# A two-FFN attention kernel: the order of the work between the last attention step and the second FFN's routed pairs

### Which function is being tuned?

```python
x = x + 0.5 * ffn(layernorm(x))       # first block
x = x + attention(layernorm(x))       # 16 heads of 8, causal, position bias
x = x + 0.5 * ffn(layernorm(x))       # second block, same weights
# ffn(h), h of 4096 rows x 128:
gates  = softmax(h @ router_w)                        # 14 routed experts
top_v, top_i = top_k(gates, 2)                        # normalized to sum 1
routed = sum over the 2 chosen of gate * silu(rms(h) * rw @ W1) @ W2      # 128 -> 256 -> 128
shared = sum over 2 more experts, for every row
return routed + shared
```

### What was edited?

- **Roots on DVE.** `half_norms` and its two breaks in POOL's scatters go, and with them two waits in `keep_pace` at moves 24 and 26. DVE computes the roots of batch 3 itself, for all eight tiles at once (`row_scales`, `root`: an integer first guess and three Newton steps, each instruction followed by a drain), after the second half's statistics, and then normalizes both chunks.
- **Second group chosen in three pieces.** `choose_tiles` takes scaled logits, maxima and indices for some tiles: 0 to 7 of group 1 after attention's step (3, 4) of the last batch, 8 to 11 after the logits of chunk 6, 12 to 15 after those of chunk 7. `choose(1, 4)` then makes the masks. Chunk 7's logits go to another bank.
- **Four units.** `SHARED_OF` of the second block falls from 8 to 4; 28 units run behind the pairs. On PE the units stand ahead of the chunks' transposes, one behind their logits.
- **The first weights ahead.** `pair_weights` of pairs 0 to 2 stands between `link(0)` and `link(2)`, that of pair 3 between `place(1, 3)` and `place(1, 4)`.
- PE enters the pairs after `cho` of both groups instead of `pos`. DVE adds the only early shared sum between `choose(1, 4)` and `place(1, 0)`.

In the first block the same instructions remain in the same order.

```diff
-SHARED_OF = (NH * CHUNKS // 2, 2 * NH)
+SHARED_OF = (NH * CHUNKS // 2, NH)
...
-LAST_NORM_AT = (19, 20)
+PACED = 19
+LATER_CHOOSE = {(3, 4): (0, BT, 2)}
+WEIGHTS_EARLY = 3
...
+        def ps_lg(f, c):
+
+            return ps_t[0] if f and c == CHUNKS - 1 else ps_l
...
-                elif f and move < LAST_NORM_AT[0]:
+                elif f and move < PACED:
                     pool.wait_ge(s_pv, 2 + (BATCH * UNITS - 1) * NS + SCATTER_STEP + move // 2)
-                elif f and move == 24:
-                    pool.wait_ge(o.xt, len(LAST_CHUNKS))
-                elif f and move == 26:
...
-            def half_norms(half):
-
-                pool.wait_ge(ffn[1].mv, BATCH + half)
-                powers((BATCH - 1) * BT + half * BT // 2, BT // 2, True)
-                pool.drain().then_inc(ffn[1].rr, 1)
 
             ffn_norms(1, range(BATCH - 1))
-            scatter(1, 0, 0, LAST_NORM_AT[0])
-            half_norms(0)
-            scatter(1, 0, *LAST_NORM_AT)
-            half_norms(1)
-            scatter(1, 0, LAST_NORM_AT[1])
-            scatter(1, 1)
+            for r in range(GROUPS):
+                scatter(1, r)
             for r in range(GROUPS):
                 gather(1, r)
 
...
+            def root(dst, arg, tmp):
+
+
+                nc.vector.tensor_scalar(dst.bitcast(I32), arg.bitcast(I32), -0.5, float(0x5f3759df),
+                                        ALU.mult, ALU.add)
+                dve.drain()
+                for _ in range(3):
+                    nc.vector.tensor_tensor(tmp, arg, dst, ALU.mult)
+                    dve.drain()
+                    nc.vector.scalar_tensor_tensor(tmp, tmp, -0.5, dst, ALU.mult, ALU.mult)
+                    dve.drain()
+                    nc.vector.scalar_tensor_tensor(dst, tmp, 1.5, dst, ALU.add, ALU.mult)
+                    dve.drain()
+
+            def row_scales(t0, n):
+
+                v = slice(t0, t0 + n)
+                arg, res, tmp = (roots[:, i, :, 0:n] for i in range(3))
+                nc.vector.tensor_scalar(arg[:, 0, :], mv[:, v, 1], 1.0 + RMS_EPS, RMS_EPS * LN_EPS,
+                                        ALU.mult, ALU.add)
+                nc.vector.tensor_scalar(arg[:, 1, :], mv[:, v, 1], LN_EPS, None, ALU.add)
+                dve.drain()
+                root(res, arg, tmp)
+                nc.vector.tensor_copy(rr[:, v], res[:, 0, :])
+                nc.vector.tensor_tensor(tmp[:, 0, :], arg[:, 0, :], res[:, 0, :], ALU.mult)
+                dve.drain()
+                nc.vector.tensor_tensor(inv_rms[:, v], tmp[:, 0, :], res[:, 1, :], ALU.mult)
+                dve.drain()
+
             def chunk_normed(f, c):
...
+                def choose_tiles(first, end, chunks):
+
+                    tiles = slice(first, end)
+                    dve.wait_ge(o.lg, chunks)
+                    nc.vector.tensor_tensor(
+                        lg[:, tiles, :],
+                        ps_lg(f, GC + chunks - 1).rearrange("p (r t e) -> p r t e", r=GROUPS, t=GT
+                                                            )[:, 1, tiles, 0:E_ROUTED],
+                        inv_rms[:, GT + first:GT + end].unsqueeze(2).to_broadcast(
+                            [P, end - first, E_ROUTED]), ALU.mult)
+                    dve.drain()
+                    for t in range(first, end):
+                        nc.vector.max(mx8[:, t, :], lg[:, t, :])
+                    dve.drain()
+                    for t in range(first, end):
+                        nc.vector.max_index(ix8[:, t, :], mx8[:, t, :], lg[:, t, :])
+
...
                     link(0)
+                    for q in range(WEIGHTS_EARLY):
+                        pair_weights(q)
                     link(2)
                     dve.drain()
                     statistics(TILES - BT // 2, BT // 2, TILES - BT // 2, mv)
-                    dve.drain().then_inc(o.mv, 1)
-                    chunk_normed(f, LAST_CHUNKS[0])
-                    chunk_normed(f, LAST_CHUNKS[1])
+                    dve.drain()
+                    row_scales(TILES - BT, BT)
+                    for c in LAST_CHUNKS:
+                        chunk_normed(f, c)
+                    choose_tiles(BT, BT + CT, 3)
+                    choose_tiles(BT + CT, GT, 4)
+                    choose(1, 4)
                     add_shared(0, NH)
-                for n in range(SHARED_FIRST if f else 0, shared):
-                    for part in range(5):
-                        if n == CHOOSE_AT[f][part]:
...
-                add_shared(shared // NH - 1, shared)
-                if f:
+                    for q in range(WEIGHTS_EARLY, WEIGHTS):
+                        pair_weights(q)
                     place(1, 4)
-
...
+                        if (g, s) in LATER_CHOOSE:
+                            choose_tiles(*LATER_CHOOSE[g, s])
...
 
                     link(0)
                     hidden(0, xT[0])
+                    link(1)
                     hidden(1, xT[0])
-                    link(1)
-                    shared_unit(0)
                     link(2)
-                    shared_unit(1)
-                    for i, c in enumerate(LAST_CHUNKS):
+                    for n in range(shared - 1):
+                        shared_unit(n)
+                    for c in LAST_CHUNKS:
                         transposes(f, c)
+                    for c in LAST_CHUNKS:
                         logits(f, c)
-                        for n in range(2 + 2 * i, 4 + 2 * i):
-                            shared_unit(n)
+                    shared_unit(shared - 1)
+                    ranks(f, 1)
                 else:
                     for n in range(2):
                         hidden(n, xT[n // NH])
@@ -1709,10 +1759,10 @@
                         if c > GC:
...
-                pe.wait_ge(o.pos, GROUPS)
+                pe.wait_ge(o.cho, GROUPS)
```

More of the change, by code:

```diff
@@ L305, in build @@
         inv_rms = sb("inv_rms", [P, TILES])
+        roots = sb("roots", [P, 3, 2, GT])
         xT2 = [sb(f"xT{i}", [P, CHUNK]) for i in range(2)]
@@ L1282, in add_shared, with pair_weights @@
                                                    rows, ALU.mult, ALU.add).then_inc(o.acc, 1)
+                def pair_weights(q):
+                    r, k = q // PAIRS, q % PAIRS
+                    both = dve.value_load(pair_e[r][0:1, k:k + 1], min_val=0, max_val=EXPERTS * E_ROUTED - 1)
+                    es = both % EXPERTS, both // EXPERTS
+                    if q >= WEIGHTS or f == 0:
+                        dve.wait_ge(o.used, RING + shared + q - WEIGHTS + 1)
+                    for a in range(2):
+                        last = nc.vector.tensor_copy(w12c[q % WEIGHTS][:, a:a + 1, :],
+                                                     w12[:, bass.ds(es[a], 1), :])
+                    last.then_inc(o.w1, 1)
                 if f == 0:
@@ L1336, in run_ffn @@
-                for q in range(WEIGHTS - 1):
-                    pair_weights(q)
+                if f == 0:
+                    for n in range(shared):
+                        for part in range(5):
+                            if n == CHOOSE_AT[part]:
+                                choose(1, part)
+                        if n in PLACE_AT:
+                            place(1, PLACE_AT.index(n))
+                        if n == SCALE_FROM:
+                            dve.wait_ge(s_wrt, 48)
+                        if n >= SCALE_FROM:
+                            scale_weights(range(2 * (n - SCALE_FROM), min(2 * (n - SCALE_FROM + 1), E_ROUTED)))
+                        if n % NH == 0 and n // NH > 0:
+                            add_shared(n // NH - 1, (n // NH) * NH)
+                    add_shared(shared // NH - 1, shared)
+                    for q in range(WEIGHTS):
+                        pair_weights(q)
@@ L1576, in _ @@
             steps(BATCH - 1, LAST_STEPS, USES_LAST, True)
-            run_ffn(1, choose, place)
+            run_ffn(1, choose, place, choose_tiles)
         @block.tensor
@@ L1711, in run_ffn @@
                     logits(f, CHUNKS - 1)
-                for n in range(SHARED_FIRST if f else 0, shared):
-                    shared_unit(n)
-                    if n == RANKS_AT[f]:
-                        ranks(f, 1)
+                    for n in range(shared):
+                        shared_unit(n)
+                        if n == RANKS_AT:
+                            ranks(f, 1)
                 def pair_transposes(q):
```

60 lines of the change are left out of this document (24 added, 36 removed).

### What does the profiler show before the change?

How to read it: one execution, slowest core, us unless ns; L and a number is a source line. 1 busy time by engine, 2 the same in 40 slices (tenths; PEclk the granted TensorE clock), 3 DMA queues, 4 the chain that set the end, 5 groups by cost and what they waited for, 6 DMA issues and landing times.

```text
span 1026.9 us, 19583 instructions
## 1 busy us (share of the span) xinstructions
PE 908.2 (88%) x6961; PEld 566.6 (55%) x6961; DVE 651.7 (63%) x1663; ACT 507.7 (49%) x824; POOL 400.9 (39%) x479
## 2 busy tenths in 40 slices
PE   3595979888888999999999999999999885999893
PEld 3465979755333444543444445445453354999772
DVE  5763324537895778887788877887868327335322
ACT  1142646422254566555655565656656632656430
POOL 6666545554650400002201014017400566645564
PEclk9698989999698999999999999999999987999996
DMA  9712546355120132400423102404000102556432
GB/s 281 229 53 88 165 124 172 97 164 121 41 48 5 54 79 48 95 4 3 129 50 67 31 1 92 88 5 91 4 3 1 36 27 73 171 153 171 121 81 58
DMA packets 84260, 85.36 MB, mean 83 GB/s; under 512 B 11732, under 2 KB 73444, under 8 KB 81700
## 3 DMA queue, kind: packets, MB, share of 16 engines
q1 hardware_dynamic: 50842, 55.08, 20.4%
q0 software_dynamic: 8192, 16.79, 5.7%
q10 hardware_dynamic: 25132, 12.26, 4.1%
HBM read 52.48 MB, written 37.45 MB: 88 GB/s over the span
## 4 chain that ended last, share of the span: by engine, by line
PE 48%; DMA 22%; DVE 10%; issue 8%; POOL 5%; POOLq 3%; ACT 2%; DVEq 2%; SPq 0%
PE banks L1845 10%; PE banks L1815 9%; PE banks L1828 9%; DMA region_c<-sorted_y,pos 9%; DMA region_a<-sorted_y,pos 5%; DMA region_b<-sorted_y,pos 4%; PE banks L1734 4%; PE banks L1746 4%; DVE nmax L1399 3%; PE banks L1831 2%; PE banks L1818 2%; POOL sorted_x L798 2%; ACT work L1062 2%; DMA m_scr<-mp 1%; DVE nmax_late_keys L1399 1%
## 5 line engine op out<-in xcount | busy, mean ns | idle before, releaser
L1062 ACT ACTIVATE work<-banks 128x1024 f32<-128x1024 f32 (+3 forms) x384 | 300.6, 812 | 217.0 <-PE banks L1831 165.2
L1399 DVE TENSOR_REDUCE nmax<-banks 128x1 f32<-128x512 f32 (+3 forms) x432 | 271.5, 665 | 59.7 <-PE banks L1818 32.0
L1815 PE MATMUL banks<-ks,qs 75*128 75x512 bf16 (+3 forms) x576 | 178.2, 340 | 11.6 <-DVE nmax L1399 6.5
L1828 PE MATMUL banks<-qs,ks 78*128 78x512 bf16 (+3 forms) x576 | 156.0, 333 | 9.2 <-DMA qs<-m_scr 6.0
L1845 PE MATMUL banks<-work,vaug 128*9 128x512 f32 (+3 forms) x1536 | 161.8, 494 | 0.0
L798 POOL DMA_INDIRECT sorted_x<-region_b,pos x112 | 113.0, 1009 | 121.7 <-DVEq L1236 63.3
L1332 DVE COPY region_c<-w 128x512 f32 x184 | 72.3, 434 | 115.6 <-PE banks L1746 106.7
L1399 DVE TENSOR_REDUCE nmax_late_keys<-banks 128x1 f32<-128x384 f32 (+3 forms) x176 | 109.2, 637 | 43.0 <-PE banks L1818 38.4
L1815 PEld LDWEIGHTS banks<-ks,qs 75*128 75x128 bf16 x576 | 55.8, 99 | 130.8 <-DVE nmax L1399 67.3
L1734 PE MATMUL banks<-xTp,region_c 128*128 128x128 f32 x736 | 102.6, 285 | 6.4 <-issue 4.2
L1831 PE MATMUL banks<-identb,maskb 128*128 128x128 bf16 x512 | 103.7, 222 | 0.0
(11 more groups left out here) (190 smaller groups left out, 1177.0 us busy)
## 6 DMA issues: line engine op xcount, KB each, us to landing
xld<-sorted_x SPq DMA_DIRECT2D x92, 128.0 KB
sorted_y<-ysb ACTq DMA_DIRECT2D x92, 128.0 KB
qs<-q_scr SPq DMA_DIRECT2D x36, 192.0 KB
ks<-k_scr SPq DMA_DIRECT2D x36, 192.0 KB
q_scr<-qp SPq DMA_DIRECT2D x15, 256.0 KB
region_c<-q_scr SPq DMA_DIRECT2D x12, 192.0 KB
region_c<-k_scr SPq DMA_DIRECT2D x12, 192.0 KB
k_scr<-kp SPq DMA_DIRECT2D x9, 256.0 KB
```

What stands on the lines that cost most here:

```text
L1062: nc.scalar.activation(pT[s % 2][pair][:, :, 0:w], ps_s[pair][:, :, 0:w], ACT.Exp).then_inc(s_e, 1)
L1399: nc.vector.tensor_reduce(dst, ps_in_turn[SLOT["bank", u * NB + n]][:, 0:len(pieces) * w].rearrange("p (h j) -> p h j", j=w), axis=AXX, op ...
L1815: last = mm(dst, qs[g][0:PASS1_ROWS, h, it * P:(it + 1) * P], ks[g][0:PASS1_ROWS, h, j0:j0 + w], start=True, stop=not diagonal)
L1828: last = mm(ps_s[pair][:, j, 0:w], ks[g][:, h, jt * P:(jt + 1) * P], qs[g][:, h, i0:i0 + w], start=True, stop=not diagonal)
```

### How long did it take before?

| | us |
|---|---|
| median of three runs | 1027.53 |
| lowest and highest | 1025.77, 1033.05 |
| profiled execution, its own time | 1028.68 |
| its span | 1026.9 |
| PE busy | 908.2 (88%) |
| DVE busy | 651.7 (63%) |
| ACT busy | 507.7 (49%) |
| POOL busy | 400.9 (39%) |

### What was expected?

The second block was taken to hang on the start of group 0's pairs, and that on POOL's scatters. The steps summed to a span of 1018.0 us, 8.9 less; 1019 was forecast as median, range 1012.5 to 1026.

### Faster or slower?

The edit saved 1.1% of the run time.

The changed kernel takes 1017.11 us as the median of four runs (1016.91 to 1019.16); the kernel before, beside it and from the runs shown, 1028.74 (1025.77 to 1033.05). The ratio is 0.9888, 95% interval 0.9858 to 0.9919. 1019 had been forecast, in a range of 1012.5 to 1026.

The account below looks back on a forecast made before the run.

Parts of the forecast that it names:

- Group 0's scatters: Second block, POOL: without breaks the last issues at 843.3 us, first pair's rows in at 847.8 instead of 860.94.
- Roots on VectorE: After the last statistics: 15 small instructions take 3.5 us, bounds 2.6 to 5.9; chunks ready at 839.8 and 841.0.
- Weights ahead: Weights of pairs 0 to 2, between the last projection's links: 3.9 us on VectorE, ending at 832.9, at price 0.
- Transposes and logits: Both chunks on PE at 1.2 GHz behind a gap: transposes end at 842.3, logits at 844.2 and 846.1.
- Pairs of group 0: Second block, PE: first hidden product at 851.7, 14.3 us earlier; the fifth pair's weights lose 0.5.
- Scatters of group 1: Second block, POOL: begin 4.2 us earlier, mostly at 1.63 each beside the pairs; last issue 903.6, PE waits some seven.
- Late units: 28 shared units behind the pairs on PE: first product at 959.4, 47.9 us in all, end 1007.3, setting the limit.
- The tail: Behind VectorE's last sum at 1013.0: 5.0 us as in the kernel before, to the end of the span.
- A: Rival: group 1's scatters keep a pitch of 1.39 us beside the pairs; median 1014, chance 0.25.
- B: Rival: at a scatter pitch of 1.77 us the four moved units cost 7.2; median 1023 to 1026, chance 0.13.
- C: Rival: VectorE's weight copies hold up the scatters' descriptors, pitch 2.0 us; median 1033, chance 0.06.
- D: Rival: PE keeps 2.4 GHz through its gap, logits end 2.0 us earlier; 1017, within the forecast, no separate chance.

Follow-up runs that it names:

- e1: Changed kernel with four instead of two of POOL's moves in flight, in both blocks; 990.05 us, ratio to the kernel before 0.9625.
- e10: Changed kernel with three instead of two of POOL's moves in flight; 992.33 us, ratio to the kernel before 0.9654.
- e2: Changed kernel without the last six of group 1's 32 scatter moves in the second block; 1017.5 us, ratio to the kernel before 0.9863.
- e3: Changed kernel with VectorE's weight copies of pairs 4 to 22, second block, cut from 512 columns to 16; 1018.2 us, ratio to the kernel before 0.9881.
- e4: Changed kernel with eight shared units ahead of the pairs again instead of four; 1020.6 us, ratio to the kernel before 0.9929.
- e8: Kernel before with four instead of two of POOL's moves in flight and nothing else; 999.47 us, ratio to the kernel before 0.9704.

### Why was the prediction right, step by step?

- **Group 0's scatters** were forecast to end at 843.3 and ended at 842.1. Covered, as said: at 849.01 PE waited for the shared sum, not for rows.
- **Roots on VectorE**: 3.5 forecast; from 834.12 to 837.47 they took 3.4. The pitch of 0.25 from the nearest small instruction held for a form that the trace of before did not have.
- **Weights ahead**: 3.9 forecast, 3.2 measured, and so the projection's sum was read at 831.95 and not 832.9. The chain ran 1.1 ahead from here.
- **Transposes and logits** ran at the lower level throughout, as charged: the granted clock fell inside the gap of 2.99, at about 838.4 and ahead of the first transpose at 838.75, and was 0.50 in 840 to 842, which is 1.2 GHz. They took 5.6 where I had 6.3, so with the 1.1 from above the logits ended at 844.3, forecast 846.1. The first scatter of group 1 came at 854.1, forecast 855.8.
- **Pairs of group 0**: 850.1, forecast 851.7. The fifth pair lost 1.04, forecast 0.5. The profile names ACT for that wait; but ACT's copy of that pair was long done (858.30, 0.38 long), and the weights copied from 860.38 ended at 861.14.
- **Scatters of group 1**: the step that decides. Begun 1.7 before the forecast, they ended at 903.6, exactly as forecast, so the pitch was 1.60 where I had 1.54 on average. That the end fits to a tenth is luck. The 1.63 of the earlier trace rows did not quite hold beside the pairs: the 21 steps from 858.03 to 893.78 took 1.70 each, 1.5 us more in all. The last seven took 1.41 each, not 1.33, for which no row stood, and that is 0.6 more. e1 and e10 show the cause of the pitch, e2 its consequence, e3 what it isn't. Group 1's rows reached PE at 908.18, forecast 908.2.
- **Late units**: forecast to end at 1007.3, ended at 1008.9. The first late product came 52.9 behind group 1's first rows, not 51.2: behind the gap of 8.0 PE ran at 0.50 again (910 to 912), which I had charged for the first gap and forgot for the second. That term was mis-sized by 1.6. Nor are they the only limit, as I had written. The last gather was forecast to land at 1008.4. Group 1's gathers began at 962.45, not 960.7 (no row stood for the 52.5 in that sum), took 46.8 and not 45.1, and the last landed at about 1011.8, an estimate from its start at 1009.25 and the 2.5 of its neighbours. That is less than 1 before VectorE began its last sum at 1012.32, and e4 shows that with four late units fewer the gathers give the same end. The forecast named one limit where two came out level.
- **The tail**: 5.0 forecast, from the profile of before; 2.7 measured. The 5.0 held POOL's late drain, which I took for the write of the output; the write itself is 2.5 in both. VectorE was through at 1014.7, 1.7 later than forecast, and the tail 2.3 shorter: two errors that cancel, and by luck the span of 1017.4 lies 0.6 from the forecast 1018.0.

The rivals: A, scatters that keep up, needed a pitch of 1.39 and fell with 1.60; e1 shows what it would have been worth. B needed 1.77. C needed 2.0, and e3 takes its cause away without effect. D, a clock that stays up, fell with 0.50 behind both gaps. The Trainium skill (TensorE: Matmul & The Clock Gate, Part 1) has an idle array fall to 1.2 GHz, and the trace agrees.

So the 9.5 between the spans, against 8.9 forecast, are 7.2 from the steps that the forecast describes and 2.3 from POOL's drain, of which it is open whether they belong to the change. In the medians the gain is 11.6, by the interval of the ratio 8.3 to 14.6; that holds 8.9 and 9.5, but not 7.2 alone. 2.05 of the difference is that the profiled execution was a slow one of its four; where the others were faster no trace shows. That the gain of 15.9 at the pairs' start would shrink to half was right, and for the reason given: the start of group 1 hangs on its scatters, which began only 5.9 earlier.

### What carries over to other kernels?

Follow the second resource behind the one that is freed: here every us won at the pairs' start beyond the scatters' own was idle time later, and two parts of the change (early weights, moved units) gave nothing in that setting that the profiled executions show. Where a queue of transfers is bounded in number, compare its pitch with the landing time over the bound before reordering anything: one number in one line was worth 27 us here, most of it ahead of this stretch, and more than twice the whole change. And a profile's tail has owners too: look at the closing instructions of every engine before carrying "the end as before" into a sum.

### What did the runs show of the hardware?

POOL's indirect transfers of one 128-row tile (64 KB) overlap beyond two in flight: with two the pitch was 1.60, with three 1.33 and with four 1.33, where the instruction itself takes 0.96 and the idle time before the next 0.30, and PE's pairs kept their 2.0 us. POOL's closing drain took 3.3 to 3.5 us in seven of the eight profiles with two in flight and 10.4 in the one of before; with three in flight it took 4.5, with four 5.8, 5.9 and, in e8, 12.3. In before and e8, the two kernels with `half_norms` on POOL, it outlasted the output, by 2.3 and 0.9. What makes it long was not tried and stays open. TensorE was granted half clock behind each of PE's gaps of 3.0 and 8.0 us; behind the second, the row from 914 to 916 shows full clock again. In e2, where the second gap is gone, it stayed at 1.00.
